# Attention and FP4 FFN block: first pass of maxima in halves within the projection, weights quantised in eight chunks, value bias folded into x + bo

### What does this kernel compute?

```python
q, k, v = (split_heads(x @ W + b) for W, b in ((Wq, bq), (Wk, bk), (Wv, bv)))
scores = einsum('bhqd,bhkd->bhqk', q, k) * scale + slopes[:, None, None] * rel
ctx = einsum('bhqk,bhkd->bhqd', softmax(scores), v)
x = layernorm(x + ctx @ Wo + bo)
h = silu(fp4_linear(x, w_gate)) * fp4_linear(x, w_up)   # fp4_linear rounds x and w
out = layernorm(x + fp4_linear(h, w_down))
```

### What does the change do?

- The first pass of maxima (32 slots of the first step and 8 of the second) is cut into 80 halves of 512 keys. They are placed between the matmuls of chunks 9 to 15, twelve a chunk, in two PSUM banks of 512; VectorE reduces each half there, between its subtractions.
- The first unit's operands are loaded in chunks 4 to 8 (5, 4, 2, 2 and 1 pieces) instead of two a chunk from chunk 7.
- Both weight slices (wide 88x512, narrow 128x176) are quantised in each of the first eight chunks, instead of one a chunk in all sixteen. The magnitude moves to ScalarE, the final product to GpSimd.
- ScalarE copies the values out of PSUM, without bias. The bias goes through Wo (two matmuls) into the row bo, which GpSimd adds to x.
- The weights' 14 groups of transposes move to the start of the attention block, in the three ring banks. wo is loaded with the weights, and the projection's loops are unrolled.

```diff
-FIRST_CHUNK = 7
+FIRST_CHUNK = S // CHUNK
 FIRST_PIECES = 14
+FIRST_BY_CHUNK = (5, 9, 11, 13, 14)
+MAX_CHUNK = FIRST_CHUNK + len(FIRST_BY_CHUNK)
+WEIGHT_CHUNKS = 8
+HALVES = 2 * (SLOTS + EARLY)
+HALVES_PER_CHUNK = 12
+DONE_SLOTS = SLOTS + EARLY
...
+def score_strips(nc, out, rows, lhs, at, rhs, rhs_at):
+    for s in range(STRIPS):
+        mm = nc.tensor.matmul(out[32 * s:32 * s + 32, :], lhs[0:rows, at + 32 * s:at + 32 * s + 32],
+                              rhs[0:rows, rhs_at:rhs_at + QC], start=True, stop=True)
+    return mm
...
-                heads = lambda rows: rows.rearrange("r (h t) -> r h t", h=HG)[:, :, 0:QC]
+                heads = lambda rows: rows.rearrange("r (h t) -> r h t", h=HG)[:, :, 0:QC + P]
...
-                    for n in range(2 * (c - FIRST_CHUNK), 2 * (c - FIRST_CHUNK) + 2):
-                        if 0 <= n < FIRST_PIECES:
+                    if FIRST_CHUNK <= c < MAX_CHUNK:
+                        ends = (0,) + FIRST_BY_CHUNK
+                        for n in range(ends[c - FIRST_CHUNK], ends[c - FIRST_CHUNK + 1]):
                             load_first(n)
...
+                for c in range(WEIGHT_CHUNKS):
+                    for j, (rows, nb) in enumerate(SLICES):
+                        x = rows_of[j][:, c * nb * 16:(c + 1) * nb * 16]
+                        pool.wait_ge(q_sems[j][6], c + 1)
+                        nc.gpsimd.tensor_tensor(x.rearrange("p (b w) -> p b w", w=16), wq[j][:].rearrange("p (b w) -> p b w", w=16),
+                                                wsc[j][:].unsqueeze(2).to_broadcast([rows, nb, 16]), ALU.mult).then_inc(w_done[j], 1)
+                for j in range(2):
+                    pool.wait_ge(w_done[j], WEIGHT_CHUNKS)
...
+                def half_slot(i):
+                    n, half = i // 2, i % 2
+                    step, n = n // SLOTS, n % SLOTS
+                    qt, h, part = n // (2 * HG), n // 2 % HG, n % 2
+                    if i == 0:
+                        pe.wait_ge(keep["first_loaded"], FIRST_PIECES * 16)
+                    if i >= 2:
+                        pe.wait_ge(half_done, i - 1)
+                    score_strips(nc, hbank[i % 2], K_MAX, keep["q_first"], step * QC + h * S + qt * P,
+                                 keep["k_first"], h * S + part * 1024 + half * QC).then_inc(half_scores, 1)
+                def halves(c, unit):
+                    i = HALVES_PER_CHUNK * (c - MAX_CHUNK) + unit
+                    if c >= MAX_CHUNK and i < HALVES:
+                        half_slot(i)
...
+                                halves(c, 4 * at + 2 * m + k)
...
+                        halves(c, 8 + t)
...
+                def absolute(j, c):
+                    if c < WEIGHT_CHUNKS:
+                        act.wait_ge(q_sems[j][3], c + 1)
+                        if c:
+                            act.wait_ge(q_sems[j][6], c)
+                        nc.scalar.activation(wt[j][:], wq[j][:], ACT.Abs, scale=ENLARGE).then_inc(q_sems[j][4], 1)
+                for c in range(CHUNKS):
+                    v, j = c // 2, c % 2
                     for n in "qk":
                         act.wait_ge(proj[n], c + 1)
-                        if not (first and j == 0):
+                        if c:
                             act.wait_ge(resid[n], c)
                             act.wait_ge(hi[n], c)
                         for m in range(2):
                             nc.scalar.activation(full[n][:, m, :], bank[n][:, m * CHUNK:(m + 1) * CHUNK], ACT.Identity,
                                                  bias=use[n][0][:, m:m + 1], scale=use[n][1]).then_inc(full_done[n], 1)
                         act.wait_ge(full_done[n], 2 * c + 2)
-                        if not first:
+                        if v:
                             act.wait_ge(stored[n][j], STORES * v)
                         nc.scalar.copy(parts[n][j][:, 0], full[n][:]).then_inc(hi[n], 1)
+                    absolute(0, c)
                     for n in "qk":
                         act.wait_ge(resid[n], c + 1)
                         nc.scalar.copy(parts[n][j][:, 1], rest[n][:]).then_inc(mid[n], 1)
-
-                for j in range(2):
-                    chunk(0, j, True)
-                with act.Fori(1, CHUNKS // 2) as v:
-                    for j in range(2):
-                        chunk(v, j, False)
...
+                    act.wait_ge(proj["v"], c + 1)
+                    nc.scalar.copy(keep["v"][:, c * 4:c * 4 + 4, :], bank["v"][:].rearrange("p (t e) -> p t e", e=E)).then_inc(v_done, 1)
+                    absolute(1, c)
...
+                def make_rest(n, c):
+                    dve.wait_ge(hi[n], c + 1)
+                    if c:
+                        dve.wait_ge(lo[n], c)
+                    nc.vector.tensor_tensor(rest[n][:], full[n][:], parts[n][c % 2][:, 0], ALU.subtract).then_inc(resid[n], 1)
+                def make_lo(n, c):
+                    dve.wait_ge(mid[n], c + 1)
+                    nc.vector.tensor_tensor(parts[n][c % 2][:, 2], rest[n][:], parts[n][c % 2][:, 1], ALU.subtract).then_inc(lo[n], 1)
+                def weight_slice(j, c):
                     rows, nb = SLICES[j]
+                    return Quantise(nc, dve, rows_of[j][:, c * nb * 16:(c + 1) * nb * 16], wq[j][:], wbig[j][:], wsc[j][:],
+                                    amax[j][:], wrs[j][:], wt[j][:], q_sems[j], c)
+                def scale_slice(job, j, c):
+                    job.block_max()
+                    job.block_scale(w_done[j] if c else None)
+                    job.block_inverse()
+                    job.normalise()
+                def reduce_half(i):
+                    dve.wait_ge(half_scores, i + 1)
+                    nc.vector.tensor_reduce(keep["half_max"][:, i:i + 1], hbank[i % 2][:], axis=mybir.AxisListType.X,
+                                            op=ALU.max).then_inc(half_done, 1)
+                for c in range(MAX_CHUNK):
+                    make_rest("q", c)
+                    if c < WEIGHT_CHUNKS:
+                        if c == 0:
+                            dve.wait_ge(ffnw_loaded, 6 * 16)
+                        wide, narrow = (weight_slice(j, c) for j in range(2))
+                        scale_slice(wide, 0, c)
+                    make_rest("k", c)
+                    if c < WEIGHT_CHUNKS:
+                        wide.add_c()
+                        wide.take_from_c()
+                    make_lo("q", c)
+                    make_lo("k", c)
+                    if c < WEIGHT_CHUNKS:
+                        scale_slice(narrow, 1, c)
+                        narrow.add_c()
+                        narrow.take_from_c()
+                for c in range(MAX_CHUNK, CHUNKS):
+                    for i in range(HALVES_PER_CHUNK):
+                        if i == 1 and c > MAX_CHUNK:
+                            make_lo("q", c - 1)
+                        if i == 4 and c > MAX_CHUNK:
+                            make_lo("k", c - 1)
+                        if i == 6:
+                            make_rest("q", c)
+                        if i == 10:
+                            make_rest("k", c)
+                        n = HALVES_PER_CHUNK * (c - MAX_CHUNK) + i
+                        if n < HALVES:
+                            reduce_half(n)
+                for n in "qk":
+                    make_lo(n, CHUNKS - 1)
+                dve.wait_ge(half_done, HALVES)
...
-                pe.wait_ge(first_loaded, FIRST_LOADS)
-                for n in range(SLOTS):
-                    if n >= 2:
-                        pe.wait_ge(mslot, n - 1)
-                    max_slot(0, n)
+                pe.wait_ge(bv_spread, 1)
+                for k in range(2):
+                    mm = nc.tensor.matmul(pvbank[:, 0:E], bvb[:, k, :], keep["wo"][:, k, :], start=k == 0, stop=k == 1)
+                mm.then_inc(bv_product, 1)
+                for n, (src, rows, cols, _) in enumerate(groups):
+                    if n >= 3:
+                        pe.wait_ge(wt_evac, n - 2)
+                    for i, a in enumerate(src):
+                        mm = nc.tensor.transpose(ring[n % 3][0:cols, i * rows:(i + 1) * rows], a, keep["ident"][0:rows, 0:rows])
+                    mm.then_inc(wt_done, 1)
+                pe.wait_ge(wt_evac, len(groups))
+                pe.wait_ge(bo_ready, 1)
                 pe.wait_ge(rest_loaded, REST_LOADS)
-                for n in range(EARLY):
-                    pe.wait_ge(mslot, SLOTS + n - 1)
-                    max_slot(1, n)
...
-                for n in range(SLOTS):
-                    reduce_slot(0, n, 0)
-                finish_max(0, 0, 0)
+                nc.vector.tensor_copy(bvb[:], keep["bv"][:].unsqueeze(2).to_broadcast([P, 2, P])).then_inc(bv_spread, 1)
+                half = keep["half_max"]
+                nc.vector.tensor_reduce(negm[:].rearrange("p t h -> p (t h)"), half[:, 0:2 * SLOTS].rearrange("p (n a) -> p n a", a=4),
```

(125 more changed lines are left out.)

21 lines of the change are left out of this document (10 added, 11 removed).

### Where does the old version spend its time?

How to read it: one execution, slowest core, us unless ns; L and a number is a source line. 1 busy time by engine, 2 the same in 40 slices (tenths; PEclk the granted TensorE clock), 3 DMA queues, 4 the chain that set the end, 5 groups by cost and what they waited for, 6 DMA issues and landing times. The chain is left out here.

```text
span 3508.4 us, 115928 instructions
## 1 busy us (share of the span) xinstructions
PE 3456.7 (99%) x44076; PEld 2000.3 (57%) x44076; DVE 3185.4 (91%) x3808; ACT 2567.2 (73%) x4689; POOL 545.9 (16%) x1038
## 2 busy tenths in 40 slices
PE   9989999999999999999999999999999998999998
PEld 5526555654555445657555554455565635777776
DVE  7989999999999999999999999999999947999997
ACT  5638888888888888888888888888888882334333
POOL 0000000000000000000000000000000004655655
PEclk9969999999999999999999999999999998999999
DMA  7821111121202020202111111112120001111110
GB/s 207 218 56 32 34 27 39 21 41 24 49 11 49 12 49 15 45 18 47 23 37 28 32 34 27 40 21 41 23 49 11 12 11 50 45 41 44 45 42 26
DMA packets 113953, 146.75 MB, mean 42 GB/s; under 512 B 24172, under 2 KB 101636, under 8 KB 110492
## 3 DMA queue, kind: packets, MB, share of 16 engines
q1 hardware_dynamic: 113574, 140.74, 17.3%
HBM read 89.82 MB, written 50.86 MB: 40 GB/s over the span
## 5 line engine op out<-in xcount | busy, mean ns | idle before, releaser
L759 ACT ACTIVATE probs<-ring 128x512 f32<-128x512 f32 x4096 | 2222.6, 598 | 485.6 <-PE ring L640 432.5
L769 DVE TENSOR_REDUCE slot_max<-max_bank 128x1 f32<-128x1024 f32 x2048 | 2406.2, 1214 | 170.1 <-PE max_bank L640 166.7
L640 PE MATMUL ring<-q_stack,k_stack 104*32 104x512 bf16 x16384 | 1529.0, 380 | 7.2 <-ACT probs L759 6.2
L640 PE MATMUL max_bank<-k_stack,q_stack 102*32 102x512 bf16 x16384 | 1333.0, 384 | 7.3 <-DVE slot_max L769 5.2
L664 PE MATMUL pv_bank<-probs,v_step 128*32 128x512 f32 x8192 | 1094.8, 592 | 0.2 <-ACT probs L759 0.2
L640 PEld LDWEIGHTS max_bank<-k_stack,q_stack 102*32 102x32 bf16 x16384 | 568.7, 97 | 560.5 <-issue 257.2
L640 PEld LDWEIGHTS ring<-q_stack,k_stack 104*32 104x32 bf16 x16384 | 572.0, 96 | 551.6 <-issue 203.7
L664 PEld LDWEIGHTS pv_bank<-probs,v_step 128*32 128x32 f32 x8192 | 319.6, 111 | 140.8 <-ACT probs L759 1.1
L1018 PE MATMUL gu_bank<-gate_up_T,xqT 128*128 128x352 f32 x1024 | 325.5, 461 | 0.9 <-ACT xqT L1096 0.9
L603 POOL TENSOR_TENSOR max_parts<-neg_max,ones 128x16 bf16<-128x16 f32 x64 | 14.4, 226 | 1658.4 <-DVE neg_max L776 1658.4
L1018 PEld LDWEIGHTS gu_bank<-gate_up_T,xqT 128*128 128x128 f32 x1024 | 190.3, 191 | 87.4 <-ACT xqT L1096 1.4
(11 more groups left out here) (94 smaller groups left out, 1903.1 us busy)
## 6 DMA issues: line engine op xcount, KB each, us to landing
k_stack<-k_parts SPq DMA_DIRECT2D x96, 256.0 KB
q_stack<-q_parts SPq DMA_DIRECT2D x90, 256.0 KB
q_parts<-parts_q SPq DMA_DIRECT2D x64, 192.0 KB, 3.2
k_parts<-parts_k SPq DMA_DIRECT2D x64, 192.0 KB, 3.4
xT<-in_xT SPq DMA_DIRECT2D x16, 512.0 KB, 3.9
x_step<-in_x SPq DMA_DIRECT2D x64, 128.0 KB, 3.7
context<-ctx_by_row SPq DMA_DIRECT2D x256, 32.0 KB, 1.7
x_plus_bo<-x_step SPq DMA_DIRECT2D x64, 128.0 KB, 1.8
```

What stands on the lines that cost most here:

```text
L640: mm = nc.tensor.matmul(out[32 * s:32 * s + 32, cols:cols + QC], lhs[0:rows, at + 32 * s:at + 32 * s + 32], rhs[0:rows, rhs_at:rhs_at + QC ...
L759: nc.scalar.activation(probs[:, t % (2 * HG), :], ring[RING_AT["score", t] % 3][:], ACT.Exp).then_inc(exped, 1)
L769: nc.vector.tensor_reduce(smax[:, par, n:n + 1], mbank[n % 2][:], axis=AX.X, op=ALU.max).then_inc(mslot, 1)
```

### How fast was the old version?

| what | value |
|---|---|
| profiled execution's own time | 3510.34 us |
| its span in the profile | 3508.4 us |
| busy over the span: TensorE, VectorE, ScalarE, GpSimd | 99%, 91%, 73%, 16% |
| projection, chunk to chunk on TensorE (first v matmul, 159.27 to 169.59 us) | 10.32 us |
| chunk 0 begins, chunk 1 begins on TensorE | 5.96 us, 18.24 us |
| twelve score strips in a row (three groups of four) at the end of attention | 0.82 us |
| moved by DMA in the first 20 us | 204 GB/s |
| issue of a chunk's q stores, of its k stores (SyncE) | 2.55 us, 3.06 us |
| median landing of such a store | 3.2 to 3.4 us |
| attention block begins (memsets, first loads) | 184.9 us |
| first maxima stored for the round trip, its second transfer issued | 225.23 us, 227.19 us |
| granted TensorE clock, 180 to 220 us | 0.50 |
| granted TensorE clock, 240 to 330 us | 1.00 |
| first FFN matmul, which waits for wo | 2904.09 us |

### What was predicted before the run?

TensorE was taken to pace the projection, VectorE the stretch behind it. Removing about 48 us of reductions, against 22 (halves), 16 (loop), 14 (stand) and 2 (clock), put attention near 245 us instead of 233; 1 back: 3521 us, 3502 to 3533.

### Did it help?

Slower: a run takes 1.2% more time than it did.

The changed kernel takes 3551.72 us (median of three, 3550.14 to 3555.94) against 3510.94 us: 1.0118 of the time before, with a 95% interval of 1.0095 to 1.0141. It is slower by 41 us. The execution profiled, the slowest of the three, took 3555.94 us, with a span of 3554.2 us.

A forecast was written before the change was run, and what follows sets the result against it.

The forecast's parts named there:

- The loop between ScalarE and VectorE: Chunks 0 to 7 of the projection: one hand-over turn takes 12.2 us against 10.32; chunk 9 starts near 117 us, 16 later.
- The stand for the last piece: Chunk 9, first half: TensorE stands still until about 132 us for the last first-unit piece, 14 us more.
- The halves at 0.27 us each: Chunks 9 to 15: 80 groups of four strips at about 0.27 us add some 22 us to TensorE.
- The low clock: Chunk 9, after TensorE's stand: it resumes at the lower clock, costing 2 us.
- Stores and block change: After the projection's last chunk: chunks end near 227 us, stores and block change near 236.
- The preparation of attention: Before attention's first scores: memsets, the maxima's round trip through DRAM and moved transposes, side by side, take 9.5 us.
- wo's earlier load: At the FFN: loading wo earlier gives back 1 us.

### Why was the prediction right in sign and wrong in size?

It forecast a slower kernel and got that, at 3521 us, 10 us over the kernel before; the change cost 41 us. The measured time lies above the upper bound of 3533 us.

The main cause of the outcome: the first pass was taken from a stretch of its own, 48.2 us long, and put on TensorE in the projection, where that engine already set the pace. There its 80 halves (four score strips each) cost 42.5 us, and the placement and its companions another 34.7 us of waiting and low clock: 15.4 from a loop of hand-overs between ScalarE and VectorE in chunks 0 to 7 and VectorE's early wait for the FFN weights, 15.0 from TensorE's stand in chunk 9 until the last piece of keys had landed, and 4.3 from the lower clock behind that. 77 us were paid ahead of the projection's end for 48 freed behind it, and 14.7 us of preparation for attention, which had run beside the pass, came to light.

Point by point:

- **The loop between ScalarE and VectorE: right.** ScalarE's next eviction stood behind the magnitude of the narrow weight slice, for which VectorE came late. Forecast 12.2 us a chunk and chunk 9 near 117 us; measured 12.10 and 116.22. With nothing changed but the place of the narrow slice's scaling on VectorE, chunks took 10.32 us again and the kernel 10.8 us less.
- **The stand for the last piece: right, the moment partly by luck.** Forecast until about 132 us; TensorE resumed at 132.27, after 14.96 us. The forecast counted 5.6 us of issuing chunk 8's stores and some 3 us of their landing behind the residual; in the trace the stores took 5.3 us to issue, from 121.81 us, and the piece itself then 5.1 us to arrive. With the pieces loaded by chunk 6 the kernel took 12.4 us less.
- **The halves at 0.27 us each, 22 us in all: the step that failed.** They cost 0.53 us each, 42.5 us. The 0.27 was read from twelve strips in a row, at the end of attention, where strips follow strips. In the projection each half stands between f32 matmuls over the whole array. There a step is 1.39 us: 0.86 of f32, about 0.21 of strips (four strips, back to back in attention: 274.28 to 274.49 us in the changed kernel) and 0.32 that neither accounts for. The timeline shows it as weight loads, 0.19 us for f32 and 0.10 us for strips, 0.29 us together, which start with the first matmul behind each change instead of ahead of it. With two halves at each place, and so half the changes, a chunk fell from 16.64 to 15.04 us and the kernel by 9.9 us. With VectorE's reductions and the waits for them left out, the step stayed at 1.39 us. With the halves left out, a chunk took 10.32 us.
- **The low clock, 2 us: too small.** 4.3 us, three steps at 2.55 and one at 2.23 instead of 1.39 us.
- **Stores and block change, 9 us from the last values to the attention block: right** (9.3 us). **The preparation of attention, 9.5 us: too small,** 14.7 us. The step that failed in it is the maxima's round trip through DRAM: its two issues were 7.28 us apart, behind 1.06 MB of query loads issued 5 us ahead of them; at the 1.96 us of before, the preparation would have taken 9.4 us. Before, those loads had had the 40 us of the pass to themselves. No run took the loads away, so that they are the cause is read from the two traces only.
- **wo's earlier load, 1 us: right at its place** (the first FFN matmul comes 8.6 us after VectorE begins to turn attention's last context, instead of 10.1). It did not show in the whole: from attention's first scores to the first FFN matmul it is 2671.6 us instead of 2671.0.

The missed terms sum to 20.5 + 2.3 + 5.2 = 28 us, which with 3521 makes 3549 us, against 3551.72 measured; the rest is not accounted for.

The Trainium skill bears on the main miss: in "TensorEngine Tiling (Array Packing)", section Key Properties, it states that changing the tiling mode, not just the tile, drains TensorE. The trace agrees, with 0.32 us for a change to 32-column strips and back; by that rule, the strips' price next to their own kind could not be carried over to a place between full-width matmuls.

What the runs leave open: with the three costs taken down together (the pieces loaded by chunk 6, the narrow slice's scaling moved ahead, the halves in pairs) the kernel takes 3518.45 us, 1.0021 of before (1.0011 to 1.0030). Whether the first pass can be placed in the projection at a gain was not found; what such a place must beat is 48 us behind it that also hid the preparation of attention.

### What carries over to other kernels?

Work moved into another stage is priced in that stage, by its neighbours there: the same four strips cost 0.21 us among strips and 0.53 us between full-width f32 matmuls, and the more places they were spread over, the more they cost. A stretch that looks like waste often covers something; list what runs beside it (here memsets, 1.06 MB of query loads and a round trip, 14.7 us) before its whole length is counted as gain. And where two in-order engines hand work to each other, add the turn of the loop, not each engine's busy time: reordering one block, with no work removed, was worth 10.8 us.

### What did the hardware show that was not expected?

- A change of shape on TensorE, from 128x128 f32 matmuls to 32-column bf16 strips and back, costs 0.32 us, whatever waits stand beside it: 1.39 us a step with VectorE's reductions and without them. A change of type between strips of one width, f32 and bf16, adds nothing that shows (0.22 us for four strips behind either).
- VectorE waited for GpSimd inside an instruction. With the narrow slice's scaling moved ahead, VectorE's addition on the narrow slice fell beside GpSimd's product of the wide one (3.11 us) and took 1.19 us instead of 0.34; both ended within 0.2 us of each other. The Trainium skill, in "SBUF — State Buffer", section Who interferes with whom, states that a VectorE instruction with two SBUF inputs contends with a GpSimd instruction that reads SBUF. The trace agrees, and it shows the other side too: GpSimd's product of the narrow slice, which started beside a subtraction of VectorE, took 1.40 us instead of 0.48, while the subtraction kept its 1.22. It cost nothing there, since neither is on the path. In the changed kernel VectorE's scale of the narrow slice (128x11, one input) lay beside the wide product and ended with it, after 0.67 us instead of 0.17, and that is part of the 12.10 us of a chunk.
- With the halves left out, TensorE's loop over two units stopped for up to 3.8 us about once a turn (337 us), 17.7 us in eight stops, and attention took 30 us longer, though nothing of it had been edited; in the kernels before and after there is one stop of about 1 us in the same stretch. The cause was not tried.
